# Channel attention: GpSimd adds three key tiles for each sum with ones, and the bf16 parts of the maxima come from two-input additions

## The chip, the cores and the metric

The kernel runs on one core of a Trainium2 chip. The metric is the time of one execution on the device in microseconds (us). Before the change it is 9289.78 us (median of three runs, 9287.57 to 9290.05).

The core has five engines with a queue each: TensorE (PE in the profile; its weight loads are PEld), VectorE (DVE), ScalarE (ACT), GpSimd (POOL), and SyncE (SP), which here only issues DMAs. They meet through semaphores.

## The reference

The input is 32 images of 64 channels and 56 x 56 pixels. Four stages follow each other: window attention with an MLP, two 1x1 convolutions on the low and high part of each image, a mask on the 38 strongest channels, and one self-attention over all 3136 pixels of an image. The change lies in that last stage:

```
q = einsum('oc,bcn->bno', Wq, x)        # 8 channels
k = einsum('oc,bcn->bon', Wk, x)        # 8 channels
v = einsum('oc,bcn->bon', Wv, x)        # 64 channels
attn = softmax(einsum('bno,bom->bnm', q, k), axis=-1)
out  = einsum('bcm,bnm->bcn', v, attn) + x
```

For every query n the softmax needs the largest score over all keys m (it is subtracted ahead of the exponential), the sum of the exponentials (the denominator), and the sum of the exponentials times v (the numerator).

## The kernel before, in words

Two images are worked on together; 16 pairs run through one loop on each engine (`pr`). A pair passes the first three stages and then the self-attention, which takes somewhat over half of the pair's time and in which both images are done side by side.

The self-attention has two passes over the scores. In the first, TensorE forms scores with queries on the partitions in chunks of 128 queries x 448 keys (`score_chunk`, L804), into one of two PSUM banks in turn, and VectorE takes the largest of each row (`largest`, L1152). In the second, the scores are formed again with keys on the partitions, now with the query's maximum taken off within the same matmul.

The second pass runs over 7 blocks of 448 queries (`b`) and in each over 25 tiles of 128 keys (`t`; the last has 64). For each tile:

- TensorE forms the scores of the next tile (`scores3`, L824, eight matmuls in bf16), then one chunk of the first pass, then the numerators of this tile (`numerators`, L835), then further chunks. The chunks of the first pass for later blocks are thus dealt out over the tiles of the second pass by a table (`chunks`): mostly two in a tile, in some tiles three, in tiles 19 and 20 of a block none, and none after tile 20 of block 5. In each pair eight of the tiles with three chunks are tiles that had a denominator step and lose it.
- ScalarE takes the exponential into `p`, a ring of 5 tiles (`weights`, L579). A ring place is free again when the numerators and the sum over it are done.
- GpSimd adds two tiles of `p` into `psum2`, a ring of 3 (L395, one addition for every two tiles; tile 24 is added to the last pair by L400).
- TensorE multiplies `psum2` with ones (`denominators`, L846, four matmuls on four parts of the array) at the tiles that the table `DENS` names, so 12 times in a block; the last of them comes at tile 1 of the next block.

Where a third chunk follows a denominator step in the same tile, that step stands between the second and the third chunk.

Each query's maximum goes into the scores as three bf16 parts. Near the end of block b, after the chunks of tile 18, VectorE makes them for the next block (`maxima_parts`, L1191 to L1196): a negated maximum over the seven chunks, a cast to bf16, the difference, a cast, the difference, a cast. Each of the six instructions waits for the one before it. TensorE then turns them by eight or six small matmuls after the numerators of tile 20 (`shift_rows`, L815), ScalarE copies them out (`shifts`, L569), and only then do the chunks of tile 21 begin. TensorE runs its queue in order: while L815 waits, everything behind it does. The chain runs seven times in a pair, once ahead of the blocks and six times inside them.

The order on each engine is written out by hand in Python loops; there is no scheduler.

Of the kernel before, what the change touches and what calls it, by code (L numbers as in the profile page):

```python
# [58 lines left out]
TILES = -(-N // MT)  # L59
LAST = N - (TILES - 1) * MT  # L60
# [4 lines left out]
QD = BQ // 2  # L65
STEPS = 23
RING = 5
SUMS = TILES // 2
RS = 3
VG = 4  # L70
VGN = -(-TILES // VG)
# [2 lines left out]
AHEAD = 2  # L74
DONE, SHIFTS = 19, 20
SLOTS = TILES - 2
DENS = {5: 0, 6: 1} | {2 * k + 3: k for k in range(2, SUMS - 1)}
LAST_DEN, INVERT, SPREAD = 1, 1, 3


# [97 lines left out]
def program(nc, a, out, pairs=PAIRS):  # L178

    es = ExitStack()  # L180
    with es:
# [46 lines left out]
        vt = sb("vt", [128, TILES, 2 * C])  # L228
        nm2, nm, nr = sb("nm2", [128, TILES, 2, ECN]), sb("nm", [128, TILES, 2]), sb("nr", [128, 2, TILES, 2])
        nmp = sb("nmp", [128, TILES, 2, PARTS], BF16)  # L230
        p = sb("p", [128, RING, 2, BQ])
        psum2 = sb("psum2", [128, RS, 2, BQ])
        ones32, spread = sb("ones32", [128, 32]), sb("spread", [128, 2, 128])
        acc, rs, inv = sb("acc", [128, BQ]), sb("rs", [128, BQ]), sb("inv", [128, QD])

# [18 lines left out]
        s_e, s_m, s_nmp, s_nrow, s_shift = map(sem, ("energy", "energy_max", "max_parts", "shift_mm", "shift"))  # L254
        s_np = sem("max_step")
        s_et, s_p, s_av, s_acc, s_rs, s_on, s_res3 = map(sem, ("energy_t", "p", "av", "sums_out", "inverse", "out_normal", "residual3"))
        s_p2s, s_dn, s_sp = map(sem, ("p_pair_sums", "denominator_mm", "inverse_spread"))

        block = es.enter_context(nc.Block())

# [80 lines left out]
        @block.gpsimd  # L341
        def _(pool):
            for t in (wq[:, :, :, :], wk[:, :, :, :], wv[:, :, :, :], wproj[:, :, :], wfc1[:, :, :], wmag[:, :], wph[:, :, :],
                      wqk[:, :], wv3[:, :], vec[:, :], w1[:, :], w2[:, :], warm[:, :], q[:, :, :], ex[:, :, :, :, :, :],
                      vh[:, :, :, :, :, :]):
                nc.gpsimd.memset(t, 0.0).then_inc(s_zero, 1)
            nc.gpsimd.memset(ones32[:, :], 1.0).then_inc(s_zero, 1)
            nc.gpsimd.memset(vt[:, TILES - 1, :], 0.0).then_inc(s_zero, 1)

            with pool.Fori(0, pairs) as pr:  # L350
                pool.wait_ge(s_ctr, pr * 2 * STRIPS + STRIPS)
                nc.gpsimd.tensor_tensor(x[:, :], x[:, :], vec[:, PB:PB + 1].broadcast_to([128, N]), ALU.add).then_inc(s_xb, 1)
# [26 lines left out]
                for c in range(BOXES):
                    box(c)  # L380
                for c in range(ECN):

                    n1 = pr * ECN + c
                    pool.wait_ge(s_p2, n1 + 1)
                    nc.gpsimd.tensor_tensor(parts[0:32, c % 3, :], rest[0:32, c % 2, :], parts[0:32, c % 3, :], ALU.subtract).then_inc(s_p3, 1)
                    if c + BOXES < ECN:
                        box(c + BOXES)

                for b in range(BLOCKS):
                    t0, k0 = (pr * BLOCKS + b) * TILES, (pr * BLOCKS + b) * SUMS  # L390
                    u0 = (pr * BLOCKS + b) * (SUMS + 1)
                    for kk in range(SUMS):
                        pool.wait_ge(s_p, t0 + 2 * kk + 2)
                        pool.wait_ge(s_dn, k0 + kk - RS + 1) if b > 0 or kk >= RS else pool.wait_ge(s_dn, k0)
                        nc.gpsimd.tensor_tensor(psum2[:, kk % RS, :, :], p[:, 2 * kk % RING, :, :], p[:, (2 * kk + 1) % RING, :, :],  # L395
                                                ALU.add).then_inc(s_p2s, 1)
                    pool.wait_ge(s_p, t0 + TILES)
                    pool.wait_ge(s_p2s, u0 + SUMS)
                    tail = psum2[0:LAST, (SUMS - 1) % RS, :, :]
                    nc.gpsimd.tensor_tensor(tail, tail, p[0:LAST, (TILES - 1) % RING, :, :], ALU.add).then_inc(s_p2s, 1)  # L400


        @block.scalar
        def _(act):
# [9 lines left out]
            with act.Fori(0, pairs) as pr:  # L414
# [156 lines left out]
                def weights(b, t):  # L571

                    n1, m = (pr * BLOCKS + b) * TILES + t, tile_rows(t)
                    act.wait_ge(s_et, n1 + 1)
                    if b > 0 or t >= RING:
                        act.wait_ge(s_av, n1 - RING + 1)
                        b1, t1 = divmod(b * TILES + t - RING, TILES)
                        act.wait_ge(s_p2s, (pr * BLOCKS + b1) * (SUMS + 1) + t1 // 2 + 1)
                    nc.scalar.activation(p[0:m, t % RING, :, :], ps[0:m, bank(b, t):bank(b, t) + 2, 0:BQ], ACT.Exp).then_inc(s_p, 1)  # L579

                def sums_out(b):
# [18 lines left out]
        def _(pe):  # L600
# [11 lines left out]
            with pe.Fori(0, pairs) as pr:  # L612
# [307 lines left out]
        def _(dve):  # L920
            v = nc.vector

            v.memset(kst[0:KP, :, N:TILES * MT], 0.0)
            v.memset(nm2[:, TILES - 1, :, :], 0.0)
            v.memset(kst[KP:KA, :, :], 1.0).then_inc(s_zero, 1)
            dve.wait_ge(s_zero, ZEROED)
            dve.wait_ge(s_w, WEIGHTS_IN)
# [29 lines left out]
            with dve.Fori(0, pairs) as pr:  # L957
# [220 lines left out]
                def maxima_parts(b):  # L1178

                    n0 = pr * BLOCKS + b  # L1180
                    dve.wait_ge(s_m, pr * CH + needed(b))
                    g = slice(first_tiles(b)[0], ENDS[b])
                    chain = [0]

                    def link(ins):

                        chain[0] += 1
                        ins.then_inc(s_np, 1)
                        dve.wait_ge(s_np, n0 * 5 + chain[0])
# [70 lines left out]
```

## Time and profile before

| | us |
|---|---|
| median of three runs | 9289.78 |
| the profiled execution | 9292.71 |
| span in its profile | 9290.9 |
| PE busy | 8025.6 (86%) |
| DVE busy | 5575.8 (60%) |
| ACT busy | 4795.2 (52%) |
| POOL busy | 3947.2 (42%) |
| PE's share of the chain that ended last | 62% |

The busy shares are means over the whole span, in which stages with different limits follow each other. PE's records overlap and their ends are modelled, so the start of one step to the start of the same step a tile later tells more than busy time. The granted clock was 1.00 or 0.99 through most of the self-attention's second pass.

### The profile page before, as it was taken

What the parts mean: (1) busy time and instruction counts of PE and PEld (TensorE: products, weight loads), DVE (VectorE), ACT (ScalarE), POOL (GpSimd) and SP (SyncE); (2) the same over time, 40 slices, a digit from 0 to 9 for tenths busy, and PEclk for the clock granted to TensorE, in tenths of its full rate; (3) what the DMA queues carried; (4) which work ended last, traced back from release to release, by engine and by line L of the source; (5) the groups of instructions that cost most, each with busy time, mean ns of one, the idle gap of its engine ahead of it and who ended that gap; (6) DMA issues with size and microseconds to landing.
All of it is one profiled execution on the core that took longest, in us unless ns stands there. A gap on an engine that the chain in (4) does not pass through costs nothing.

```text
span 9290.9 us, 264319 instructions
## 1 busy us (share of the span) xinstructions
PE 8025.6 (86%) x105962; PEld 3967.0 (43%) x105962; DVE 5575.8 (60%) x9800; ACT 4795.2 (52%) x6549; POOL 3947.2 (42%) x2198
## 2 busy tenths in 40 slices
PE   5888988889888898888979889798897988979889
PEld 3344443434434344443444434444344443444434
DVE  3756747567475674756747566475665756557465
ACT  4454554545545455454554545545455454554545
POOL 1452534525345253452524426244262443625435
PEclk9898999989999898998989989899898998989989
DMA  0000000000000000000000000000000000000000
GB/s 12 9 9 8 2 9 9 9 8 2 16 2 9 8 2 16 2 9 8 2 16 2 9 8 2 15 2 9 8 2 15 2 9 8 2 15 2 9 1 9
DMA packets 14826, 70.65 MB, mean 8 GB/s; under 512 B 8673, under 2 KB 9409, under 8 KB 9409
## 3 DMA queue, kind: packets, MB, share of 16 engines
q1 hardware_dynamic: 13504, 52.37, 1.5%
q8 instruction: 910, 14.91, 0.7%
q14 instruction: 412, 3.37, 0.1%
HBM read 26.67 MB, written 25.69 MB: 6 GB/s over the span
## 4 chain that ended last, share of the span: by engine, by line
PE 62%; DVE 15%; issue 13%; ACT 7%; POOL 3%; DVEq 0%; ACTq 0%; POOLq 0%
PE ps L835 20%; PE ps L804 11%; PE ps L824 9%; DVE nm L1152 5%; PE ps L846 5%; PE ps L738 2%; PE ps L732 2%; DVE ex L981 2%; DVE nmax L972 2%; ACT k L453 2%; PE ps L667 2%; POOL za L375 2%; PE ps L640 1%; PE ps L770 1%; PE ps L645 1%
## 5 line engine op out<-in xcount | busy, mean ns | idle before, releaser
L1152 DVE TENSOR_REDUCE nm<-ps 128x1 f32<-128x448 f32 x5600 | 3349.7, 622 | 1305.9 <-PE ps L804 1286.5
L395 POOL TENSOR_TENSOR psum<-p 128x896 f32<-128x896 f32 x1344 | 2835.0, 2109 | 2393.7 <-ACT p L579 2381.1
L579 ACT ACTIVATE p<-ps 128x896 f32<-128x896 f32 (+1 forms) x2800 | 2566.2, 917 | 2301.4 <-PE ps L824 2217.8
L835 PE MATMUL ps<-p,vt 128*32 128x448 f32 x22400 | 2722.5, 543 | 9.5 <-ACT acc L586 8.9
L804 PE MATMUL ps<-kst,qst 96*32 96x448 bf16 x21952 | 2182.5, 368 | 229.7 <-DVE nm L1152 189.9
L824 PE MATMUL ps<-qst,kst 99*32 99x448 bf16 x21952 | 1696.3, 355 | 11.7 <-ACT qst L569 11.7
L804 PEld LDWEIGHTS ps<-kst,qst 96*32 96x32 bf16 x21952 | 630.0, 95 | 1507.5 <-DVE nm L1152 956.2
L824 PEld LDWEIGHTS ps<-qst,kst 99*32 99x32 bf16 x21952 | 689.2, 97 | 625.5 <-issue 332.6
L835 PEld LDWEIGHTS ps<-p,vt 128*32 128x32 f32 x22400 | 715.4, 110 | 412.4 <-ACT p L579 101.8
L358 POOL TENSOR_TENSOR ex<-ex,rden 128x784 f32<-128x784 f32 x256 | 414.0, 1639 | 1025.6 <-DVE rden L994 1025.6
L846 PE MATMUL ps<-psum,ones 128*32 128x224 f32 x10752 | 805.0, 352 | 36.9 <-POOL psum L400 36.9
L846 PEld LDWEIGHTS ps<-psum,ones 128*32 128x32 f32 x10752 | 365.4, 110 | 517.7 <-issue 375.7
L375 POOL TENSOR_TENSOR za<-za,lowy 128x224 f32<-128x224 f32 x224 | 140.3, 645 | 996.9 <-ACT zr L514 996.9
L1202 DVE RECIPROCAL inv<-ps 128x224 f32<-128x224 f32 x112 | 173.7, 1551 | 645.5 <-PE ps L846 645.5
L972 DVE TENSOR_REDUCE nmax<-ps 128x16 f32<-128x784 f32 x256 | 248.3, 970 | 476.1 <-PE ps L667 476.1
L468 ACT ACTIVATE ex<-ex 128x784 f32<-128x784 f32 x256 | 223.7, 874 | 476.4 <-DVE ex L981 476.4
L667 PE MATMUL ps<-k,q 32*64 32x98 f32 x8192 | 241.5, 273 | 113.5 <-ACT k L453 113.5
L678 PE MATMUL ps<-c_ident,ex 128*128 128x128 f32 x2048 | 290.0, 287 | 55.2 <-ACT pt L472 54.7
L770 PE MATMUL ps<-y,wqk 128*96 128x448 f32 x224 | 140.2, 714 | 213.4 <-DVE y L1145 191.5
L732 PE MATMUL ps<-xc,wfc 128*128 128x392 f32 x512 | 257.6, 594 | 49.9 <-DVE xc L1031 49.9
L502 ACT ACTIVATE hid<-ps,vec 128x392 f32<-128x392 f32 x256 | 148.5, 587 | 278.8 <-PE ps L732 278.6
L667 PEld LDWEIGHTS ps<-k,q 32*64 32x64 f32 x8192 | 196.7, 148 | 216.8 <-issue 216.8
(187 smaller groups left out, 8251.1 us busy)
## 6 DMA issues: line engine op xcount, KB each, us to landing
x<-in_x SPq DMA_DIRECT2D x16, 1568.0 KB, 6.5
out<-y SPq DMA_DIRECT2D x16, 1568.0 KB, 7.0
vec<-in_qkv_b SPq DMA_DIRECT2D x24, 0.1 KB, 1.5
sel<-in_sel SPq DMA_DIRECT2D x1, 144.0 KB, 2.2
spread<-in_spread SPq DMA_DIRECT2D x1, 128.0 KB, 2.2
wproj<-in_proj_w SPq DMA_DIRECT2D x8, 4.0 KB, 1.6
wfc<-in_fc_w SPq DMA_DIRECT2D x3, 32.0 KB, 1.9
wqk<-in_WqT SPq DMA_DIRECT2D x6, 2.0 KB, 1.9
```

Source lines behind the costliest of these rows:

```text
L358: nc.gpsimd.tensor_tensor(probs, probs, rden[:, g, :, :].unsqueeze(3).broadcast_to([128, HP, 2 * DUO, T]), ALU.mult).then_inc(s_pn, 1)
L375: last = nc.gpsimd.tensor_tensor(zs, zs, lows, ALU.add)
L395: nc.gpsimd.tensor_tensor(psum2[:, kk % RS, :, :], p[:, 2 * kk % RING, :, :], p[:, (2 * kk + 1) % RING, :, :], ALU.add).then_inc(s_p2s, 1)
L579: nc.scalar.activation(p[0:m, t % RING, :, :], ps[0:m, bank(b, t):bank(b, t) + 2, 0:BQ], ACT.Exp).then_inc(s_p, 1)
L667: last = mm(ps[TP * (w % 2):TP * (w % 2) + TP, h, d * 2 * T:(d + 1) * 2 * T], q[r, w, :], k[r, :, w, :], start=True, stop=True)
L732: mm(ps[:, 4 + u % 2, 0:SC], wfc1[:, u % 2, :], xc[:, s * SC:s * SC + SC], start=True, stop=True).then_inc(s_f1, 1)
L804: last = mm(ps[r:r + 32, 6 + n % 2, 0:EC], qst[0:KP, i, g * MT + r:g * MT + r + 32], kst[0:KP, i, e * EC:e * EC + EC], start=True, stop=True)
L824: last = mm(ps[r:r + 32, bank(b, t) + i, 0:BQ], kst[:, i, t * MT + r:t * MT + r + 32], qst[:, i, b * BQ:b * BQ + BQ], start=True, stop=True)
L835: last = mm(ps[r:r + 32, 4, 0:BQ], vt[:, t, r:r + 32], p[:, t % RING, r // C, :], start=t == 0, stop=t == TILES - 1)
L846: last = mm(ps[32 * r:32 * r + 32, 5, 0:QD], ones32[:, :], psum2[:, k % RS, r // 2, r % 2 * QD:r % 2 * QD + QD], start=k == 0, stop=k == S ...
L972: v.tensor_reduce(nmax[:, g, :, :], ps[:, 2 * g:2 * g + 2, 0:SC].rearrange("p b (x t) -> p b x t", t=T), X_AXIS, ALU.max, negate=True).the ...
L1152: v.tensor_reduce(nm2[0:m, g, i, e:e + 1], ps[0:m, 6 + n % 2, 0:EC], X_AXIS, ALU.max).then_inc(s_m, 1)
```

## The change

GpSimd now adds three tiles for each sum: the first addition joins tiles 3k and 3k+1 into `psum3`, and a second adds tile 3k+2 in place, after it has waited for the first. A block has 8 sums and 17 additions (8 x 2, and one for tile 24), where it had 12 sums and 13 additions. TensorE multiplies with ones 8 times in a block, at tiles 5, 7, 10, 13, 16, 19 and 22 and at tile 1 of the next block. In `maxima_parts` the three casts become additions of a tile of zeros with bf16 output.

```diff
-SUMS = TILES // 2
+SUMS = TILES // 3
+ADDS = 2 * SUMS + 1
-DENS = {5: 0, 6: 1} | {2 * k + 3: k for k in range(2, SUMS - 1)}
+DENS = {5: 0} | {3 * k + 4: k for k in range(1, SUMS - 1)}
...
+def summed(t):
+    return ADDS if t == TILES - 1 else t // 3 * 2 + max(t % 3, 1)
...
                     for kk in range(SUMS):
-                        pool.wait_ge(s_p, t0 + 2 * kk + 2)
+                        sums = psum3[:, kk % RS, :, :]
+                        pool.wait_ge(s_p, t0 + 3 * kk + 2)
                         pool.wait_ge(s_dn, k0 + kk - RS + 1) if b > 0 or kk >= RS else pool.wait_ge(s_dn, k0)
-                        nc.gpsimd.tensor_tensor(psum2[:, kk % RS, :, :], p[:, 2 * kk % RING, :, :], p[:, (2 * kk + 1) % RING, :, :],
-                                                ALU.add).then_inc(s_p2s, 1)
+                        nc.gpsimd.tensor_tensor(sums, p[:, 3 * kk % RING, :, :], p[:, (3 * kk + 1) % RING, :, :], ALU.add).then_inc(s_p3s, 1)
+                        pool.wait_ge(s_p, t0 + 3 * kk + 3)
+                        pool.wait_ge(s_p3s, u0 + 2 * kk + 1)
+                        nc.gpsimd.tensor_tensor(sums, sums, p[:, (3 * kk + 2) % RING, :, :], ALU.add).then_inc(s_p3s, 1)
...
-                        act.wait_ge(s_p2s, (pr * BLOCKS + b1) * (SUMS + 1) + t1 // 2 + 1)
+                        act.wait_ge(s_p3s, (pr * BLOCKS + b1) * ADDS + summed(t1))
...
-                    pe.wait_ge(s_p2s, n0 * (SUMS + 1) + k + (2 if k == SUMS - 1 else 1))
+                    pe.wait_ge(s_p3s, n0 * ADDS + (ADDS if k == SUMS - 1 else 2 * k + 2))
...
                     link(v.tensor_reduce(nm[:, g, :], nm2[:, g, :, :], X_AXIS, ALU.max, negate=True))
-                    link(v.tensor_copy(nmp[:, g, :, 0], nm[:, g, :]))
+                    link(v.tensor_tensor(nmp[:, g, :, 0], nm[:, g, :], zeros[:, g, :], ALU.add))
                     link(v.tensor_tensor(nr[:, 0, g, :], nm[:, g, :], nmp[:, g, :, 0], ALU.subtract))
-                    link(v.tensor_copy(nmp[:, g, :, 1], nr[:, 0, g, :]))
+                    link(v.tensor_tensor(nmp[:, g, :, 1], nr[:, 0, g, :], zeros[:, g, :], ALU.add))
                     link(v.tensor_tensor(nr[:, 1, g, :], nr[:, 0, g, :], nmp[:, g, :, 1], ALU.subtract))
-                    v.tensor_copy(nmp[:, g, :, 2], nr[:, 1, g, :]).then_inc(s_nmp, 1)
+                    v.tensor_tensor(nmp[:, g, :, 2], nr[:, 1, g, :], zeros[:, g, :], ALU.add).then_inc(s_nmp, 1)
```

How the order on three engines changes is shown at three places. The line numbers of the changed kernel are some ten higher than those of the kernel before.

GpSimd near the end of block 0, before: L395 is one addition of two tiles, here of tiles 16 and 17, 18 and 19, 20 and 21; the other rows compute the numbers that are waited for.

```order
L395 TENSOR_TENSOR psum2<-p 128x896
L393 REGISTER_ALU
L394 REGISTER_ALU
L395 TENSOR_TENSOR psum2<-p 128x896
L393 REGISTER_ALU
L394 REGISTER_ALU
L395 TENSOR_TENSOR psum2<-p 128x896
```

And now: L406 is the second addition for tiles 15 to 17, L403 and L406 then join tiles 18, 19 and 20.

```order
L406 TENSOR_TENSOR psum3<-psum3,p 128x896
L401 REGISTER_ALU
L402 REGISTER_ALU
L403 TENSOR_TENSOR psum3<-p 128x896
L404 REGISTER_ALU
L405 REGISTER_ALU
L406 TENSOR_TENSOR psum3<-psum3,p 128x896
```

Where one addition waited for tiles 18 and 19 and the next for tile 21, the addition for tile 20 now stands directly behind that for 18 and 19.

TensorE in tile 17 of block 0, before: the numerators (L835), the second chunk (L804), a denominator step (L846), the third chunk, the scores of tile 19 (L824), and the first chunk of tile 18.

```order
L835 MATMUL ps<-p,vt 32x448 x4
L800 REGISTER_ALU
L804 MATMUL ps<-kst,qst 32x448 x4
L842 REGISTER_ALU
L846 MATMUL ps<-psum2,ones32 32x224 x4
L800 REGISTER_ALU
L804 MATMUL ps<-kst,qst 32x448 x4
L824 MATMUL ps<-qst,kst 32x448 x8
L800 REGISTER_ALU
L804 MATMUL ps<-kst,qst 32x448 x4
```

And now, with L845 for the numerators, L814 for the chunks and L834 for the scores:

```order
L845 MATMUL ps<-p,vt 32x448 x4
L810 REGISTER_ALU
L814 MATMUL ps<-kst,qst 32x448 x4
L810 REGISTER_ALU
L814 MATMUL ps<-kst,qst 32x448 x4
L834 MATMUL ps<-qst,kst 32x448 x8
L810 REGISTER_ALU
L814 MATMUL ps<-kst,qst 32x448 x4
```

The denominator step has left this tile (it is now at tiles 16 and 19), and the second and third chunk follow each other directly.

VectorE in tile 18 of block 0, before: the last chunk's maximum (L1152) and the chain behind it.

```order
L1152 TENSOR_REDUCE nm2<-ps 128x1
L1191 TENSOR_REDUCE nm<-nm2 128x6
L1189 ISA
L1192 CAST nmp<-nm 128x6
L1189 REGISTER_ALU
L1193 TENSOR_TENSOR nr<-nm,nmp 128x6
L1189 REGISTER_ALU
L1194 CAST nmp<-nr 128x6
L1189 REGISTER_ALU
L1195 TENSOR_TENSOR nr<-nr,nmp 128x6
L1189 REGISTER_ALU
L1196 CAST nmp<-nr 128x6
```

And now:

```order
L1163 TENSOR_REDUCE nm2<-ps 128x1
L1202 TENSOR_REDUCE nm<-nm2 128x6
L1200 ISA
L1203 TENSOR_TENSOR nmp<-nm,zeros 128x6
L1200 REGISTER_ALU
L1204 TENSOR_TENSOR nr<-nm,nmp 128x6
L1200 REGISTER_ALU
L1205 TENSOR_TENSOR nmp<-nr,zeros 128x6
L1200 REGISTER_ALU
L1206 TENSOR_TENSOR nr<-nr,nmp 128x6
L1200 REGISTER_ALU
L1207 TENSOR_TENSOR nmp<-nr,zeros 128x6
```

The chain keeps its place, its length and its order; five of its six instructions now read two tensors.

## Rows read from the trace of the kernel before

**Rows 1.** The page's summary: busy us, share of the span, instructions.

```profile
PE 8025.6 (86%) x105962; PEld 3967.0 (43%) x105962; DVE 5575.8 (60%) x9800; ACT 4795.2 (52%) x6549; POOL 3947.2 (42%) x2198
```

**Rows 2.** Busy time in a stretch of block 0: stretch, length, engines, clock, DMA.

```profile
4935.00:4982.00 47.00, 45.52 (x714) 19.79 (x713) 34.56 (x60) 24.73 (x29) 27.24 (x13) 0.99 0.01 2
```

**Rows 3.** Timeline, TensorE, block 0: start, length, engine, line, operation, tiles.

```profile
4956.42 0.55 PE L824 MATMUL ps<-qst,kst 99*32 99x448 bf16 x8
...
4957.94 0.55 PE L824 MATMUL ps<-qst,kst 99*32 99x448 bf16 x8
...
4959.84 0.55 PE L824 MATMUL ps<-qst,kst 99*32 99x448 bf16 x8
...
4961.54 0.55 PE L824 MATMUL ps<-qst,kst 99*32 99x448 bf16 x8
...
4963.78 0.55 PE L824 MATMUL ps<-qst,kst 99*32 99x448 bf16 x8
```

**Rows 4.** The costliest groups: busy us, mean ns of one | idle before.

```profile
L395 POOL TENSOR_TENSOR psum<-p 128x896 f32<-128x896 f32 x1344 | 2835.0, 2109 | 2393.7 <-ACT p L579 2381.1
...
L846 PE MATMUL ps<-psum,ones 128*32 128x224 f32 x10752 | 805.0, 352 | 36.9 <-POOL psum L400 36.9
```

**Rows 5.** The first cast of the chain: duration in ns, min/median/max.

```profile
L1192 DVE CAST nmp<-nm x112: 178/852/1400, 325.6 to 9233.6; 128x8 bf16<-128x8 f32 x64, 128x6 bf16<-128x6 f32 x48
```

**Rows 6.** Waits between 4935 and 5213 us: us in total, times, longest.

```profile
PE ps L815 <- DVE nmp L1196: 2.0, 6, 0.5
```

**Rows 7.** Timeline, the chain in block 1.

```profile
5017.34 2.09 POOL L395 TENSOR_TENSOR psum<-p 128x896 f32<-128x896 f32 x1 [1.31 <-ACT p L579]
...
5017.89 0.92 ACT L579 ACTIVATE p<-ps 128x896 f32<-128x896 f32 x1 [0.71 <-PE ps L824]
...
5018.76 0.70 DVE L1192 CAST nmp<-nm 128x8 bf16<-128x8 f32 x1
...
5019.50 0.17 DVE L1193 TENSOR_TENSOR nr<-nm,nmp 128x8 f32<-128x8 f32 x1
...
5020.35 0.44 PE L815 MATMUL ps<-ident,nmp 128*3 128x128 bf16 x5 [0.24 <-DVE nmp L1196]
...
5020.56 2.09 POOL L395 TENSOR_TENSOR psum<-p 128x896 f32<-128x896 f32 x1 [1.13 <-ACT p L579]
```

**Rows 8.** Timeline, earlier stage: a two-input DVE operation alone and beside GpSimd.

```profile
5274.63 0.57 DVE L966 TENSOR_TENSOR xc<-xc,lv 128x392 f32<-128x392 f32 x1 [0.27 <-ACT lv L437]
...
5284.90 3.31 POOL L358 TENSOR_TENSOR ex<-ex,rden 128x784 f32<-128x784 f32 x2 [11.30 <-DVE rden L994]
...
5285.85 0.99 DVE L966 TENSOR_TENSOR xc<-xc,lv 128x392 f32<-128x392 f32 x1
```

**Rows 9.** That GpSimd line: duration in ns, min/median/max.

```profile
L358 POOL TENSOR_TENSOR ex<-ex,rden x256: 1514/1519/1848, 107.0 to 8815.7; 128x784 f32<-128x784 f32 x128
```

**Rows 10.** Timeline, end of block 5 and end of block 6.

```profile
5203.05 2.10 POOL L395 TENSOR_TENSOR psum<-p 128x896 f32<-128x896 f32 x1 [1.61 <-ACT p L579]
...
5207.45 0.92 ACT L579 ACTIVATE p<-ps 128x896 f32<-128x896 f32 x1
...
5209.71 2.10 POOL L395 TENSOR_TENSOR psum<-p 128x896 f32<-128x896 f32 x1 [1.64 <-ACT p L579]
...
5211.89 2.08 POOL L400 TENSOR_TENSOR psum<-psum,p 64x896 f32<-64x896 f32 x1
...
5213.93 2.10 POOL L395 TENSOR_TENSOR psum<-p 128x896 f32<-128x896 f32 x1
...
5250.40 0.59 PE L846 MATMUL ps<-psum,ones 128*32 128x224 f32 x8 [2.30 <-POOL psum L400]
```

**Rows 11.** Busy time and granted clock (PEclk, after POOL) in three short stretches.

```profile
4931.00:4933.00 2.00, 1.15 (x12) 0.89 (x16) 0.00 (x0) 1.07 (x2) 0.00 (x0) 0.50 0.00 0
...
4935.00:4937.00 2.00, 2.00 (x28) 0.67 (x27) 0.99 (x2) 0.59 (x2) 1.27 (x1) 0.74 0.03 8
...
5250.40:5251.10 0.70, 0.58 (x8) 0.15 (x8) 0.05 (x1) 0.00 (x0) 0.00 (x0) 1.00 0.00 0
```

More of the change, by code:

```diff
@@ L230, in program @@
         nmp = sb("nmp", [128, TILES, 2, PARTS], BF16)
+        zeros = sb("zeros", [128, TILES, 2])
         p = sb("p", [128, RING, 2, BQ])
-        psum2 = sb("psum2", [128, RS, 2, BQ])
+        psum3 = sb("psum3", [128, RS, 2, BQ])
         ones32, spread = sb("ones32", [128, 32]), sb("spread", [128, 2, 128])
@@ L256, in program @@
         s_et, s_p, s_av, s_acc, s_rs, s_on, s_res3 = map(sem, ("energy_t", "p", "av", "sums_out", "inverse", "out_normal", "residual3"))
-        s_p2s, s_dn, s_sp = map(sem, ("p_pair_sums", "denominator_mm", "inverse_spread"))
+        s_p3s, s_dn, s_sp = map(sem, ("p_sums", "denominator_mm", "inverse_spread"))
         block = es.enter_context(nc.Block())
@@ L390, in _ @@
                     t0, k0 = (pr * BLOCKS + b) * TILES, (pr * BLOCKS + b) * SUMS
-                    u0 = (pr * BLOCKS + b) * (SUMS + 1)
+                    u0 = (pr * BLOCKS + b) * ADDS
                     for kk in range(SUMS):
-                        pool.wait_ge(s_p, t0 + 2 * kk + 2)
+                        sums = psum3[:, kk % RS, :, :]
+                        pool.wait_ge(s_p, t0 + 3 * kk + 2)
                         pool.wait_ge(s_dn, k0 + kk - RS + 1) if b > 0 or kk >= RS else pool.wait_ge(s_dn, k0)
-                        nc.gpsimd.tensor_tensor(psum2[:, kk % RS, :, :], p[:, 2 * kk % RING, :, :], p[:, (2 * kk + 1) % RING, :, :],
-                                                ALU.add).then_inc(s_p2s, 1)
+                        nc.gpsimd.tensor_tensor(sums, p[:, 3 * kk % RING, :, :], p[:, (3 * kk + 1) % RING, :, :], ALU.add).then_inc(s_p3s, 1)
+                        pool.wait_ge(s_p, t0 + 3 * kk + 3)
+                        pool.wait_ge(s_p3s, u0 + 2 * kk + 1)
+                        nc.gpsimd.tensor_tensor(sums, sums, p[:, (3 * kk + 2) % RING, :, :], ALU.add).then_inc(s_p3s, 1)
                     pool.wait_ge(s_p, t0 + TILES)
-                    pool.wait_ge(s_p2s, u0 + SUMS)
-                    tail = psum2[0:LAST, (SUMS - 1) % RS, :, :]
-                    nc.gpsimd.tensor_tensor(tail, tail, p[0:LAST, (TILES - 1) % RING, :, :], ALU.add).then_inc(s_p2s, 1)
+                    pool.wait_ge(s_p3s, u0 + 2 * SUMS)
+                    tail = psum3[0:LAST, (SUMS - 1) % RS, :, :]
+                    nc.gpsimd.tensor_tensor(tail, tail, p[0:LAST, (TILES - 1) % RING, :, :], ALU.add).then_inc(s_p3s, 1)
         @block.scalar
@@ L845, in denominators @@
                     for r in range(4):
-                        last = mm(ps[32 * r:32 * r + 32, 5, 0:QD], ones32[:, :], psum2[:, k % RS, r // 2, r % 2 * QD:r % 2 * QD + QD],
+                        last = mm(ps[32 * r:32 * r + 32, 5, 0:QD], ones32[:, :], psum3[:, k % RS, r // 2, r % 2 * QD:r % 2 * QD + QD],
                                   start=k == 0, stop=k == SUMS - 1)
@@ L924, in _ @@
             v.memset(nm2[:, TILES - 1, :, :], 0.0)
+            v.memset(zeros[:, :, :], 0.0)
             v.memset(kst[KP:KA, :, :], 1.0).then_inc(s_zero, 1)
```

## The prediction

> **What bounds the kernel now.** I read the page's summary first, then the self-attention's second pass by stretches, then its tiles in order of time. TensorE is busy for 86% of the span [rows 1], and in block 0 for 45.5 of 47 us at full clock, while VectorE works 34.6 us and GpSimd 27.2 [rows 2]. So in the blocks TensorE's queue sets the pace, and a step taken out of it is worth its full length, unless its place was cover for something.
>
> The tiles show what a step costs. From one start of the scores (L824) to the next [rows 3]: tile 12 with two chunks 4957.94 - 4956.42 = 1.52 us; tile 13 with two chunks and a denominator step 1.90; tile 14 with three chunks and no such step 1.70; tile 15 with two chunks and the step 2.24. A denominator step is 1.90 - 1.52 = 0.38 us. Tile 15 takes 2.24 - 1.90 = 0.34 us more than tile 13: tile 14's last two chunks follow each other directly, and VectorE's maxima are not through when the next chunk wants its bank. Tile 12 follows tile 11, which has three chunks with the denominator step between them, and shows no such loss. I take 0.35 us for each three-chunk tile that loses its step.
>
> The second place to look is the chain of the maxima. Its first cast takes 178 ns at best and 852 in the median [rows 5]. In block 1 the cast starts at 5018.76, while GpSimd adds tiles 18 and 19 (5017.34 to 5019.43), and ends at 5019.46, just behind it [rows 7]. It is held until GpSimd is done. TensorE waits for the chain: 2.0 us in the six blocks of a pair, 0.33 each [rows 6].
>
> **The change part by part.** Durations are from the profiled execution, 9292.7 us (span 9290.9 and 1.8 around it), 2.9 us over the median of the runs; the sum is made against it and 2.9 taken off at the end.
>
> Denominators. Four of twelve steps go in each block. In blocks 0 to 4 that is 20, and in block 5 three ahead of the chain: 23 x 0.38 = 8.74 us less in a pair. After that GpSimd sets the pace (below), and I count no more.
>
> Lost cover. Eight three-chunk tiles in a pair lose the step between their second and third chunk: 8 x 0.35 = 2.80 us more.
>
> GpSimd's load. An addition takes 2.10 us [rows 4]. A dependent one starts 0.08 us after the one before (5209.71 + 2.10 to 5211.89), an independent one even 0.04 before its end (5211.89 + 2.08 to 5213.93) [rows 10]. So three tiles cost 2.10 + 0.08 + 2.10 - 0.04 = 4.24 us. Three tiles with two chunks and a denominator step last 3 x 1.52 + 0.38 = 4.94 us, so GpSimd keeps up in blocks 0 to 5. A first addition starts 0.16 us after its second tile's exponential (5019.48 + 0.92 to 5020.56) [rows 7], and the second ends 2.10 + 0.08 + 2.10 later; the third tile comes 1.52 us after the second, so the sum is ready 2.9 us behind it. TensorE wants it after two more tiles (3.04 us) and the numerators of the last: no wait there. In block 6 a tile without chunks takes TensorE about 1.52 - 2 x 0.18 = 1.16 us (0.18 is 1.70 - 1.52), three with a denominator step 3.86: there GpSimd is the slower one. Eight threes, the last tile and some 0.1 to the denominators make 8 x 4.24 + 0.04 + 0.08 + 2.08 + 0.1 = 36.2 us, to which I add 0.3 for a residual addition on VectorE that gets between: 36.5. Before, block 6 took 5250.40 - 5213.93 = 36.5 [rows 10]. It gets neither shorter nor longer, but its start moves.
>
> The chain. The casts become additions with two inputs in SBUF, of the same few elements. What such an addition does beside GpSimd is seen in an earlier stage. L966 takes 0.57 us alone, and 0.99 when it starts at 5285.85 while GpSimd's L358 runs (two from 5284.90, the first to about 5286.41): it ends 0.43 us after that, about its bare work, and the second L358 is longer in turn (3.31 us for two, at 1.51 each alone) [rows 8, 9]. The two-input operation was held to the end of GpSimd's, then GpSimd waited for it. So the new first addition is held as the cast was. The Trainium skill states it as a rule (SBUF — State Buffer, section SBUF: two separate sides): VectorE and GpSimd share a port pair, a VectorE operation with two SBUF inputs takes it too, and the loser is blocked for the whole instruction. The trace agrees with its 0.99 against 0.57 us.
>
> What differs is what GpSimd does next. Before, it had nothing to do until 5020.56, and the five other links ran in the gap. Now the addition for tile 20 stands directly behind: its exponential is there at 5017.89 + 0.92 = 5018.81 [rows 7], so it starts at 5019.43 + 0.08 = 5019.51 and runs to 5021.61. The second link starts at 5019.50 and the third 0.2 us later. Either the second or the third meets GpSimd at work and is held to 5021.64. From the start of the second link to TensorE's L815 it is 5020.35 - 5019.50 = 0.85 us, with 0.17 of it the second link: TensorE gets on at 5021.64 + 0.68 = 5022.3 if the second is held, 0.2 us less if the third is. That is 1.97 or 1.77 us later than before; I take 1.9. GpSimd's next sum needs tile 22, which lies behind L815 in TensorE's queue, so the chain is held once more and not twice. Behind L815 wait the scores of tile 22 and all that follows, and ScalarE's shifts. Nothing covers it: TensorE was waiting there already. The bounds are 0.33 us less (no hold, TensorE's wait gone) and 1.97 us more.
>
> In blocks 0 to 4 this is 5 x 1.9 = 9.50 us. In block 5 it comes in as block 6's late start. Addition 18 and 19 ends at 5205.15 and that for tile 20 at 5207.33; exponential 22 starts 1.9 later than 5207.45 and ends at 5210.27 [rows 10]. Then GpSimd adds 21 and 22 from 5210.43, 23 from 5212.60, tile 24 from 5214.78 to 5216.86, and begins block 6 at 5216.82 instead of 5213.93: 2.89 us.
>
> Sum for a pair: -8.74 + 2.80 + 9.50 + 2.89 = 6.45 us, and for 16 pairs 103 us. 9292.7 + 103 - 2.9 = 9393 us, 1.1% slower.
>
> **The rivals.** First, the additions aren't held by GpSimd. By the Trainium skill (Advanced Engine Details and Errata, section Mode Summary) VectorE and GpSimd interfere in VectorE's two-port modes, and a float32 tensor_tensor has none (VectorE: DVE Perf Modes, section Why tensor_tensor can't do 2×_2P or 4×). For it speaks only that the two-input links of the chain took their 0.17 us [rows 7], and none met GpSimd at work; L966 speaks against. Then TensorE's wait goes: 5 x -0.33 = -1.65. Block 6 starts after exponential 22 (5208.37 - 0.33), three additions and the last tile at 5214.59, 0.66 late. -8.74 + 2.80 - 1.65 + 0.66 = -6.93 a pair: 9292.7 - 111 - 2.9 = 9179 us.
>
> Second, the first link is held but the rest get ahead of the next GpSimd addition, as L966 got between two L358; it decides if VectorE's request, 0.2 us after the last, always comes first. The chain is as long as before and block 6 starts at 5214.92, 0.99 late: -8.74 + 2.80 + 0.99 = -4.95 a pair, 9211 us. Against it: a GpSimd addition that waits needs one free moment, and each link holds the port for a few elements only.
>
> Third, TensorE's longer idle time of some 2.2 us in each block lets its clock fall. At the end of a pair it stayed at 1.00 after 2.30 us of waiting [rows 10, 11], which speaks against. After a fall the engine ran at 0.50 (1.2 GHz) from its restart at about 4931.9 to 4936.0 [rows 11], which loses 2 us; 96 times 2 is 192, so 9585 us.
>
> Fourth, the denominator steps give nothing back, because VectorE's maxima (34.6 of 47 us) set the pace once they are gone. Then neither the 8.74 nor the 2.80 count: 12.39 a pair, 9488 us.
>
> **How the numbers follow.** Forecast 0.71, first rival 0.12, second 0.08, third 0.05, fourth 0.03; 0.01 is left. The forecast's own range is 9363 to 9430: the hold between 1.77 and 1.97, and 2 us a pair for the rest. The range that should hold the time 8 times in 10 takes in both faster rivals: 9165 to 9440. A measurement of this kernel tells about 0.2% (19 us) from no change. Slower by more than that: forecast, third and fourth, less a little for a smaller hold, 0.75; faster 0.21; within it 0.04.
>
> **What would show it.** In the profile after: L856, the denominators, with two thirds of the matmuls of L846; tiles of two chunks still 1.52 us apart; the first link L1203 with a median of some 0.85 us, and L1204 or L1205 at about 2 us beside it; waits of PE at L825 of some 2.2 us in each block, near 13 us a pair against 2.0; block 6 about as long as before. The forecast is wrong if L1203 takes 170 ns next to a running addition (first rival), if only L1203 is long (second), or if the granted clock falls after L825 (third).

## The result, and the profile after

The changed kernel takes 9476.31 us (median of four runs, 9472.27 to 9484.33), against 9288.88 (9287.57 to 9290.05) before: 1.0203 times as long, 95% interval 1.0185 to 1.0221. That is 187 us more, where 103 were forecast. The profiled execution took 9484.33, its span 9482.5. The mean granted clock of its span is 0.914, and was 0.929.

The page's summary, and three of the costliest groups (busy us, mean ns of one | idle before, releaser):

```profile
PE 8023.1 (85%) x102378; PEld 3861.5 (41%) x102378; DVE 5729.2 (60%) x9801; ACT 4800.7 (51%) x6549; POOL 4879.5 (51%) x2646
...
L403 POOL TENSOR_TENSOR psum<-p 128x896 f32<-128x896 f32 x896 | 1881.4, 2100 | 1386.5 <-ACT p L589 1386.0
L406 POOL TENSOR_TENSOR psum<-psum,p 128x896 f32<-128x896 f32 x896 | 1892.1, 2112 | 231.7 <-ACT p L589 174.1
...
L856 PE MATMUL ps<-psum,ones 128*32 128x224 f32 x7168 | 536.6, 361 | 58.8 <-POOL psum L410 54.9
```

Beside [rows 1, 4]: TensorE has 3584 matmuls fewer, all of them denominators (7168 for 10752), and they take 268 us less. Yet PE's busy time is the same, 8023.1 for 8025.6: its other work has become longer by as much. GpSimd is busy 932 us longer, and its additions cost the 2.10 us each that they cost before.

The five links of the chain behind its reduction, duration in ns as min/median/max:

```profile
L1203 DVE TENSOR_TENSOR nmp<-nm,zeros x112: 173/745/1052, 327.1 to 9421.7; 128x8 bf16<-128x8 f32 x64, 128x6 bf16<-128x6 f32 x48
L1204 DVE TENSOR_TENSOR nr<-nm,nmp x112: 165/167/172, 327.3 to 9422.4; 128x8 f32<-128x8 f32 x64, 128x6 f32<-128x6 f32 x48
L1205 DVE TENSOR_TENSOR nmp<-nr,zeros x112: 173/1941/1951, 327.5 to 9422.6; 128x8 bf16<-128x8 f32 x64, 128x6 bf16<-128x6 f32 x48
L1206 DVE TENSOR_TENSOR nr<-nr,nmp x112: 165/167/170, 327.8 to 9424.6; 128x8 f32<-128x8 f32 x64, 128x6 f32<-128x6 f32 x48
L1207 DVE TENSOR_TENSOR nmp<-nr,zeros x112: 171/173/179, 328.0 to 9424.8; 128x8 bf16<-128x8 f32 x64, 128x6 bf16<-128x6 f32 x48
```

The first link takes 745 ns in the median, held as the first cast was (852) [rows 5]. The third link takes 1.94 us, in the median and nearly at the most. The second, fourth and fifth are not held: none takes more than 179 ns. What the hold costs stands in the waits of TensorE over the whole span (us in total, times, longest), after:

```profile
PE ps L825 <- DVE nmp L1207: 224.5, 112, 2.1
```

and before:

```profile
PE ps L815 <- DVE nmp L1196: 65.8, 112, 2.1
```

Of either sum 33.6 us belong to the 16 chains ahead of the blocks (the experiment yield1, below, leaves these alone and has 33.6 in 16 times). The 96 waits inside the blocks have grown from 0.335 us to 1.99.

One such place in the timeline of after, in block 3 of a pair (start, length, engine, line, operation, tiles, wait before it):

```profile
5208.64 2.12 POOL L403 TENSOR_TENSOR psum<-p 128x896 f32<-128x896 f32 x1 [0.64 <-ACT p L589]
...
5210.07 0.73 DVE L1203 TENSOR_TENSOR nmp<-nm,zeros 128x8 bf16<-128x8 f32 x1
...
5210.84 0.17 DVE L1204 TENSOR_TENSOR nr<-nm,nmp 128x8 f32<-128x8 f32 x1
...
5210.84 2.11 POOL L406 TENSOR_TENSOR psum<-psum,p 128x896 f32<-128x896 f32 x1
...
5211.04 1.95 DVE L1205 TENSOR_TENSOR nmp<-nr,zeros 128x8 bf16<-128x8 f32 x1
...
5213.02 0.17 DVE L1206 TENSOR_TENSOR nr<-nr,nmp 128x8 f32<-128x8 f32 x1
...
5213.45 0.44 PE L825 MATMUL ps<-ident,nmp 128*3 128x128 bf16 x5 [2.03 <-DVE nmp L1207]
```

L1203 ends 0.04 us after the addition of tiles 18 and 19 (5208.64 + 2.12 = 5210.76). L1204 and the addition of tile 20 start together at 5210.84, and L1204 takes its bare 0.17 us. L1205 comes 0.2 us into that addition and ends at 5212.99, 0.04 after it. TensorE has waited 2.03 us.

What follows shows in stretches of 1 us at this place (stretch, length, then busy time of PE, PEld, DVE, ACT and POOL with their instructions, granted clock, DMA):

```profile
5212.00:5213.00 1.00, 0.00 (x0) 0.00 (x0) 0.99 (x1) 0.00 (x0) 0.96 (x1) 1.00 0.00 0
5213.00:5214.00 1.00, 0.55 (x15) 0.55 (x16) 0.34 (x2) 0.12 (x1) 0.00 (x0) 1.00 0.00 0
5214.00:5215.00 1.00, 0.51 (x10) 0.00 (x1) 0.00 (x0) 0.98 (x3) 0.00 (x0) 0.63 0.00 0
5215.00:5216.00 1.00, 1.00 (x8) 0.44 (x12) 0.38 (x1) 0.89 (x1) 0.00 (x0) 0.50 0.00 0
...
5220.00:5221.00 1.00, 1.00 (x20) 0.42 (x14) 0.53 (x1) 0.00 (x0) 1.00 (x1) 0.50 0.00 0
5221.00:5222.00 1.00, 1.00 (x21) 0.54 (x17) 0.28 (x2) 0.40 (x1) 0.47 (x1) 0.96 0.00 0
```

While TensorE waits, and when it resumes at 5213.45, the clock stands at 1.00. About 0.8 us later it falls to 0.50 (1.2 of 2.4 GHz) and stays there until about 5221. From the chain of each block to the next, 96 times in all, after has 69 such falls, with 270 us at 0.50 in all, 3.9 each; before has none. The time from TensorE's start behind the wait to the fall is not the same everywhere: it goes from nothing (0.06 us ahead of the start) to 2.1 us, with 1.2 in the median. The stretch from the second chain of a pair to the end of block 5 has a mean clock of 0.97 after:

```profile
5066.00:5321.00 255.00, 234.11 (x3463) 108.72 (x3459) 183.29 (x302) 129.36 (x150) 189.30 (x91) 0.97 0.01 2
```

and of 1.00 before:

```profile
4969.00:5215.00 246.00, 235.95 (x3650) 114.42 (x3646) 174.26 (x302) 129.75 (x151) 146.71 (x70) 1.00 0.01 2
```

To compare kernels I cut the second pass at two kinds of instruction: the start of each chain's first reduction (C) and of each block's reciprocal (R). The means over 16 pairs, in us, with two experiments from below:

| stretch | before | after | fill | yield2 |
|---|---|---|---|---|
| first chain to block 0's chain | 40.78 | 39.94 | 40.30 | 40.34 |
| block 0: chain to reciprocal | 15.28 | 16.92 | 16.00 | 14.21 |
| blocks 1 to 4: reciprocal to chain, sum | 131.24 | 128.74 | 128.75 | 128.75 |
| blocks 1 to 4: chain to reciprocal, sum | 55.10 | 66.06 | 60.81 | 53.59 |
| block 5: reciprocal to chain | 32.62 | 31.82 | 31.82 | 31.81 |
| block 5: chain to reciprocal | 11.64 | 13.87 | 13.27 | 11.48 |
| block 6 | 35.57 | 36.57 | 36.56 | 36.68 |
| the whole second pass | 322.24 | 333.93 | 327.50 | 316.86 |

After loses 11.69 us a pair, 187 in 16: all of it lies here. What is left of the span scatters between kernels that are alike there (4129 to 4157 us), so differences of whole times below some 20 us are not read as an effect of the second pass. Within it the first stretch alone scatters from 39.94 to 40.34 between after, casts3, yield2 and fill, whose instructions are alike there.

### The profile page after: what moved, and what is told of

It is laid out like the page before. It is cut to its first block, busy times and chain, and to the rows that moved or that the text cites. A ratio compares the mean times of both kernels' runs of the same rounds, so it can differ in the third digit from the quotient of the medians.

```text
span 9482.5 us, 258384 instructions
## 1 busy us (share of the span) xinstructions
PE 8023.1 (85%) x102378; PEld 3861.5 (41%) x102378; DVE 5729.2 (60%) x9801; ACT 4800.7 (51%) x6549; POOL 4879.5 (51%) x2646
## 4 chain that ended last, share of the span: by engine, by line
PE 55%; DVE 17%; issue 16%; ACT 7%; POOL 4%; DVEq 0%; POOLq 0%; ACTq 0%
PE ps L845 18%; PE ps L814 11%; PE ps L834 7%; DVE nm L1163 6%; PE ps L856 2%; PE ps L748 2%; PE ps L742 2%; DVE nmp L1205 2%; DVE ex L992 2%; DVE nmax L983 2%; PE ps L677 2%; ACT k L463 2%; POOL za L382 1%; PE ps L650 1%; PE ps L780 1%
## 5 line engine op out<-in xcount | busy, mean ns | idle before, releaser
L845 PE MATMUL ps<-p,vt 128*32 128x448 f32 x22400 | 2800.1, 556 | 14.5 <-ACT acc L596 7.9
L403 POOL TENSOR_TENSOR psum<-p 128x896 f32<-128x896 f32 x896 | 1881.4, 2100 | 1386.5 <-ACT p L589 1386.0
L814 PE MATMUL ps<-kst,qst 96*32 96x448 bf16 x21952 | 2184.9, 373 | 246.8 <-DVE nm L1163 213.3
L406 POOL TENSOR_TENSOR psum<-psum,p 128x896 f32<-128x896 f32 x896 | 1892.1, 2112 | 231.7 <-ACT p L589 174.1
L834 PE MATMUL ps<-qst,kst 99*32 99x448 bf16 x21952 | 1733.4, 361 | 11.8 <-ACT qst L579 11.8
L814 PEld LDWEIGHTS ps<-kst,qst 96*32 96x32 bf16 x21952 | 631.4, 96 | 1620.9 <-DVE nm L1163 1096.4
L834 PEld LDWEIGHTS ps<-qst,kst 99*32 99x32 bf16 x21952 | 699.0, 99 | 713.8 <-issue 396.3
L845 PEld LDWEIGHTS ps<-p,vt 128*32 128x32 f32 x22400 | 716.9, 112 | 446.2 <-ACT p L589 125.4
L856 PE MATMUL ps<-psum,ones 128*32 128x224 f32 x7168 | 536.6, 361 | 58.8 <-POOL psum L410 54.9
L856 PEld LDWEIGHTS ps<-psum,ones 128*32 128x32 f32 x7168 | 231.5, 112 | 423.1 <-issue 243.5
L392 POOL TENSOR_TENSOR parts<-rest,parts 32x448 bf16<-32x448 f32 x112 | 114.6, 1023 | 368.8 <-ACT parts L552 368.8
```

The source lines that it names most:

```text
L403: nc.gpsimd.tensor_tensor(sums, p[:, 3 * kk % RING, :, :], p[:, (3 * kk + 1) % RING, :, :], ALU.add).then_inc(s_p3s, 1)
L406: nc.gpsimd.tensor_tensor(sums, sums, p[:, (3 * kk + 2) % RING, :, :], ALU.add).then_inc(s_p3s, 1)
L814: last = mm(ps[r:r + 32, 6 + n % 2, 0:EC], qst[0:KP, i, g * MT + r:g * MT + r + 32], kst[0:KP, i, e * EC:e * EC + EC], start=True, stop=True)
L834: last = mm(ps[r:r + 32, bank(b, t) + i, 0:BQ], kst[:, i, t * MT + r:t * MT + r + 32], qst[:, i, b * BQ:b * BQ + BQ], start=True, stop=True)
L845: last = mm(ps[r:r + 32, 4, 0:BQ], vt[:, t, r:r + 32], p[:, t % RING, r // C, :], start=t == 0, stop=t == TILES - 1)
```

## The experiments

Nine kernels ran. Diffs are against the changed kernel where nothing else is said.

**casts3: the casts are back, sums of three stay.** Theory: the third link is held by the addition of tile 20. Rival: only a link with two SBUF inputs is held, a cast isn't.

```diff
-v.tensor_tensor(nmp[:, g, :, 0], nm[:, g, :], zeros[:, g, :], ALU.add)
+v.tensor_copy(nmp[:, g, :, 0], nm[:, g, :])
...
```

> The sums of three with ones and nothing else: the three casts of the kernel before stand again in the chain. If the port is what holds the chain, a cast is held like an addition: the first link to the end of the sum of tiles 18 and 19, the third by nearly 2 us beside the addition of tile 20, and the time is that of the changed kernel, 9476 us within 15. If the additions of zeros are the culprit and casts get through, the third cast takes 0.18 us and the time is near 9211.

Measured 9479.16 us, ratio to before 1.0206 (1.0189 to 1.0223). The third link, now a cast:

```profile
L1205 DVE CAST nmp<-nr x112: 178/1946/1955, 327.1 to 9415.6; 128x8 bf16<-128x8 f32 x64, 128x6 bf16<-128x6 f32 x48
```

A cast and a two-input addition are held alike, and the clock falls here too, 76 times in the 96 blocks. The loss comes with the sums of three.

**adds2: the kernel before, with additions for casts.** This is the other half of the change alone.

```diff
-v.tensor_copy(nmp[:, g, :, 0], nm[:, g, :])
+v.tensor_tensor(nmp[:, g, :, 0], nm[:, g, :], zeros[:, g, :], ALU.add)
...
```

> The additions of zeros and nothing else: GpSimd adds two tiles for each sum as before. If an addition and a cast are held alike, the first link keeps its median of some 0.8 us, no later link meets GpSimd at work, and the time is 9289 us within 10. If additions are not held as long as casts, TensorE's wait for the chain goes: 96 x 0.33 = 32 us less, 9257.

Measured 9306.99 us, ratio 1.0019 (1.0010 to 1.0029). The first link:

```profile
L1194 DVE TENSOR_TENSOR nmp<-nm,zeros x112: 173/855/1397, 326.9 to 9257.8; 128x8 bf16<-128x8 f32 x64, 128x6 bf16<-128x6 f32 x48
```

It is the cast's 852 ns again [rows 5]. The second pass takes 322.36 us for 322.24, so the additions cost nothing there. The whole time is 18 us longer and so outside the 10 us expected. The two traced spans differ by 24.2 us, of which 22.3 lie outside the second pass, where no instruction of the loop was changed; before's trace has 1179 us at a clock of 0.50 there and this one 1236. I take it for scatter between builds, which is not shown.

**yield2: the addition of tile 20 waits for the chain.**

```diff
+if kk == 6 and b + 1 < BLOCKS:
+    pool.wait_ge(s_nmp, pr * BLOCKS + b + 2)
 pool.wait_ge(s_p, t0 + 3 * kk + 3)
...
 nc.gpsimd.tensor_tensor(sums, sums, p[:, (3 * kk + 2) % RING, :, :], ALU.add)
```

> The changed kernel, but GpSimd's second addition for tiles 18 to 20 also waits until the chain of the maxima is done. Theory: the hold of the third link is the cause, and the clock's falls follow from TensorE's longer idle time. Then the chain is as long as before, TensorE waits some 0.3 us for it, the granted clock stays at 1.00 in the blocks, and the time is that of the second rival, 9211 us within 20. Rival: the 83 us over the forecast come from something else in the sums of three (GpSimd's load, lost cover): then about 9211 + 83 = 9294.

Measured 9195.40 us, ratio 0.9891 (0.9875 to 0.9908). The third link is free:

```profile
L1207 DVE TENSOR_TENSOR nmp<-nr,zeros x112: 171/176/182, 326.1 to 9143.8; 128x8 bf16<-128x8 f32 x64, 128x6 bf16<-128x6 f32 x48
```

The clock doesn't fall in any block, and the same stretch as above takes 240 us in place of 255:

```profile
4934.00:5174.00 240.00, 229.32 (x3482) 106.09 (x3478) 172.38 (x302) 130.11 (x151) 189.35 (x91) 1.00 0.01 2
```

The addition of tile 20 starts 1.09 us after the end of the one before it, where it was 0.08. One GpSimd addition moved by 1 us turns a loss of 187 us into a gain of 93. So the place of the addition of tile 20 is the cause. This run doesn't tell the held link from the clock, since both went.

**fill: TensorE works while the chain is held.** It does matmuls that nobody reads: five times the eight matmuls of the scores of tile 20, into a bank that is free then. The hold stays, only TensorE's idle time goes.

```diff
+FILL = 5
...
+for d in range(FILL if b > 0 else 0):
+    for i in range(2):
+        for r in range(0, MT, 32):
+            mm(ps[r:r + 32, bank(b - 1, SHIFTS) + i, 0:BQ], kst[:, i, SHIFTS * MT + r:SHIFTS * MT + r + 32],
+               qst[:, i, (b - 1) * BQ:b * BQ], start=True, stop=True)
 pe.wait_ge(s_nmp, n1 + 1)
```

> The changed kernel, but ahead of its wait for the chain TensorE repeats the scores of tile 20 five times (1.9 us, into a free bank; nobody reads them). The chain is held as in the changed kernel. If the 83 us over the forecast are the clock's falls after the idle time, the clock now stays at 1.00 in the blocks and the time is 9393 us within 15. If they are anything else, the time stays at 9476 or goes above it.

Measured 9383.27 us, ratio 1.0100 (1.0083 to 1.0117): 93 us faster than the changed kernel, by doing more work. The third link is held as in the changed kernel:

```profile
L1211 DVE TENSOR_TENSOR nmp<-nr,zeros x112: 173/1973/2003, 327.5 to 9325.1; 128x8 bf16<-128x8 f32 x64, 128x6 bf16<-128x6 f32 x48
...
5016.00:5267.00 251.00, 240.93 (x3724) 113.12 (x3716) 183.49 (x303) 129.77 (x151) 189.84 (x91) 1.00 0.01 2
```

In the second row, the same stretch as above, the clock is 1.00. This separates the two: the hold with the rest of the change costs 327.50 - 322.24 = 5.26 us a pair (84 us), and the falls of the clock cost 333.93 - 327.50 = 6.43 a pair (103 us), 1.1 for each block. By the stretches from chain to reciprocal alone, without the scatter of the first stretch, the falls cost 6.77 (108 us).

The trace of after says the same by itself. In blocks 1 to 4 the way from chain to reciprocal takes 15.15 us in the mean of the 15 blocks without a fall (15.07 to 15.26), as in fill (15.20); it takes 16.61 in the 39 with a shorter fall and 18.19 in the ten whose fall lasts nearly 7 us.

**yield1: the whole last sum before tile 21 waits.** The same wait stands ahead of the first addition, that of tiles 18 and 19.

```diff
 for kk in range(SUMS):
+    if kk == 6 and b + 1 < BLOCKS:
+        pool.wait_ge(s_nmp, pr * BLOCKS + b + 2)
     pool.wait_ge(s_p, t0 + 3 * kk + 2)
```

> The changed kernel, but GpSimd's first addition for tiles 18 to 20 (and so the second, too) waits until the chain of the maxima is done. Theory of the port: no link is held, all six take about 0.2 us, TensorE does not wait at the chain, and the time is that of the first rival, 9179 us within 20. Rival: the sums now come too late for the denominator step at tile 22 or for the ring, and what TensorE gains at the chain it waits there: 9211 or more.

Measured 9214.24 us, ratio 0.9921 (0.9904 to 0.9937): not the 9179 us expected of the port alone, but near the rival's 9211, though the place is another than it named. The wait has moved to GpSimd, and TensorE's is left only ahead of the blocks:

```profile
POOL psum L405 <- DVE nmp L1209: 324.2, 96, 3.9
...
PE ps L827 <- DVE nmp L1209: 33.6, 16, 2.1
```

No link is held, yet the second pass takes 316.97 us, as in yield2 (316.86). What each of blocks 0 to 4 gains (0.1 to 0.2) block 5 gives back: GpSimd is late there, and from its chain to its reciprocal 12.84 us go by for 11.48. So a free first link gives nothing on balance when GpSimd pays for it. The medians of the two kernels differ by 19 us; their traced spans differ by 9.7, of which 1.8 lie in the second pass.

**onelink: each link reads one tensor, and GpSimd doesn't wait.** If what is held are operations with two SBUF inputs and casts, reductions should pass. The rounding to bf16 is a maximum over one element, the difference a sum over two or three elements of one tile. That makes eight links for six.

```diff
+def one(dst, src, negate=False):
+    return v.tensor_reduce(dst, src.unsqueeze(3), X_AXIS, ALU.max, negate=negate)
...
-link(v.tensor_tensor(nmp[:, g, :, 0], nm[:, g, :], zeros[:, g, :], ALU.add))
-link(v.tensor_tensor(nr[:, 0, g, :], nm[:, g, :], nmp[:, g, :, 0], ALU.subtract))
...
+link(one(nmp[:, g, :, 0], nw[:, g, :, 0]))
+link(one(nw[:, g, :, 1], nmp[:, g, :, 0], True))
+link(v.tensor_reduce(nr[:, 0, g, :], nw[:, g, :, 0:2], X_AXIS, ALU.add))
...
```

> The changed kernel, but the chain is made of eight reductions with one input each in place of the additions and subtractions with two (rounding as a maximum over one element, a difference as a sum over two or three). GpSimd is not asked to wait. If two inputs in SBUF are what makes a VectorE operation wait for GpSimd, no link is held, the chain lasts 8 x 0.21 = 1.7 us, TensorE waits about 0.2 us, and the time is 9179 to 9211. If any VectorE operation that reads and writes SBUF is held, the time stays near 9476.

Measured 9205.18 us, ratio 0.9910 (0.9893 to 0.9926). Five of the eight links:

```profile
L1203 DVE TENSOR_REDUCE nmp<-nw x112: 164/169/177, 326.2 to 9145.6; 128x8 bf16<-128x8 f32 x64, 128x6 bf16<-128x6 f32 x48
...
L1203 DVE TENSOR_REDUCE nmp<-nr x224: 166/170/175, 326.8 to 9146.8; 128x8 bf16<-128x8 f32 x64, 128x6 bf16<-128x6 f32 x48
...
L1203 DVE TENSOR_REDUCE nw<-nmp x224: 160/164/176, 326.4 to 9146.4; 128x8 f32<-128x8 bf16 x64, 128x6 f32<-128x6 bf16 x48
```

They take at most 177 ns, beside the same additions of GpSimd; of the other three links the first, over seven maxima, takes at most 215 and the sums at most 179. So it is the form of the link that lets GpSimd hold it. By the Trainium skill (SBUF — State Buffer, section SBUF: two separate sides) a VectorE operation in a two-port mode or with two SBUF inputs shares an exclusive lock with a GpSimd operation that reads SBUF, and whoever starts first has it for the whole instruction. The trace of after agrees with it in the 1941 ns of L1205, which starts 0.18 to 0.20 us behind the addition of tile 20, and in L1204, which starts 7 to 21 ns ahead of it in all 96 blocks and is not held. That the addition then waited for L1204 doesn't show: it takes 2.10 us in the median there, as elsewhere.

**beforeyield: the kernel before, whose addition of tiles 18 and 19 waits for the chain.** How much of the gain does this wait give without sums of three?

```diff
+if kk == 9 and b + 1 < BLOCKS:
+    pool.wait_ge(s_nmp, pr * BLOCKS + b + 2)
 pool.wait_ge(s_p, t0 + 2 * kk + 2)
```

> The kernel before, but GpSimd's addition of tiles 18 and 19 waits until the chain of the maxima is done. If the hold of the first cast is what TensorE waited for there, its 0.33 us in each of 96 chains go: 9289 - 32 = 9257 us. If that wait was the chain's own length, 9289.

Measured 9277.63 us, ratio 0.9987 (0.9977 to 0.9996). The first cast is free:

```profile
L1194 DVE CAST nmp<-nm x112: 173/178/182, 325.6 to 9212.1; 128x8 bf16<-128x8 f32 x64, 128x6 bf16<-128x6 f32 x48
```

The second pass takes 320.63 us, 1.61 less a pair (26 us), most of the 32 expected; the whole time lies between the two that were expected. yield1 makes GpSimd wait in the same way with sums of three, and its second pass is 3.66 us a pair shorter still (59 us). So of the gain in yield1's second pass (5.27 a pair, 84 us) most belongs to the sums of three, once they don't hold the chain.

**best: yield1, with the denominators where they cover the third chunk.** In after, nine tiles of a pair with three chunks lost the step between their last two, and one (tile 22 of block 0) gained one. Here the table names tiles with three chunks first: the nine have it back, and three more get one.

```diff
-DENS = {5: 0} | {3 * k + 4: k for k in range(1, SUMS - 1)}
...
+DENS[0] = {5: 0, 8: 1, 11: 2, 14: 3, 17: 4, 19: 5, 22: 6}
+DENS[1] = {6: 0, 9: 1, 12: 2, 15: 3, 17: 4, 19: 5, 22: 6}
+for b in range(2, 6):
+    DENS[b] = {5: 0, 7: 1, 11: 2, 13: 3, 16: 4, 19: 5, 22: 6}
```

> As the kernel in which the first addition for tiles 18 to 20 waits for the chain, and with the denominator steps put into tiles with three chunks where a sum is ready: in block 0 at 5, 8, 11, 14, 17, 19, 22, in block 1 at 6, 9, 12, 15, 17, 19, 22, in blocks 2 to 5 at 11 in place of 10. Twelve more three-chunk tiles in a pair have the step between their second and third chunk. Theory of the cover: 12 x 0.35 x 16 = 67 us under that kernel, near 9112. If the loss behind such tiles comes from something else, the two are alike.

Measured 9142.85 us, ratio 0.9839 (0.9823 to 0.9856), 71 us less than yield1, where 67 were expected. The second pass falls from 316.97 to 313.11 us, 3.86 a pair (62 us). A step in the right place is thus cover, as the prediction had it, and this kernel beats both.

**best2: the chain of onelink with that table.**

> The chain of eight one-input reductions and the denominator steps in the tiles with three chunks, and no wait of GpSimd for the chain. In the kernel where GpSimd waits, block 6 starts later, since the sums of block 5's end come late (1.4 us a pair more from the last chain to the reciprocal behind it than with one-input links). Theory: without that wait the second pass of a pair is some 0.8 us shorter than in that kernel, 13 us in all, so near 9130. Rival: the longer chain (eight links) lets TensorE wait after all, and the two are alike or this one is slower than 9143.

Measured 9150.17 us, ratio 0.9852 (0.9836 to 0.9869). The 9130 us of the theory did not come; the time is near best's, as the rival had it. The second pass takes 312.94 us, as in best (313.11). Block 5 is shorter by the 1.5 us that GpSimd no longer waits (11.32 for 12.85), but the first stretch is longer by 1.21 (40.10 for 38.89), with the longer chain ahead of the blocks.

## Why the prediction was wrong

The direction, the chain's hold and its place were as forecast. The size was not: 187 us where 103 stood, and the range ended at 9440. What failed is the step that left TensorE's clock at 1.00: the sum had no term for it, and it cost 103 us. Step by step, with fill as the measure where the clock is kept apart:

- **Denominators and lost cover**: right. Nine tiles lose their step, not eight; tile 22 of block 0 gains one, so the 8 of the sum is right as the balance. By 0.38 us for a step and 0.35 for a lost cover, a block up to its chain becomes 0.44 us shorter in block 0 (3 steps, 2 covers), 0.09 in block 1 (3 and 3) and 0.79 in blocks 2 to 5 (3 and 1). The table gives 0.48 for the first, and 0.80 for block 5 (32.62 to 31.82); blocks 1 to 4 together give 2.49, where 0.09 + 3 x 0.79 is 2.46. The fourth rival falls with it.
- **The chain's hold**: right in its place, high in its price where TensorE had waited longer before. The first link waits for the sum of tiles 18 and 19, the second slips through, the third waits for the addition of tile 20, and TensorE for them: the 1.77 us of that branch against 1.65 by the waits (1.99 - 0.335). In blocks 1 to 4 the wait grew by 1.76 us (0.25 to 2.02), in block 0 by 1.42 (0.43 to 1.85) and in block 5 by 1.46 (0.56 to 2.02). From a chain to the reciprocal the forecast was 1.9 - 0.38 = 1.52 us more; fill has 5.71 in blocks 1 to 4, 1.43 each. In block 0, which gains a cover at tile 22, it was 1.17, and fill has 0.72, which fits the shorter growth of the wait there (1.42 - 0.38 - 0.35 = 0.69). The first and second rival fall: L1205 was held, in all blocks.
- **Block 6**: nearly right. GpSimd paces it, its threes 4.25 us apart for 4.24 forecast. In fill block 5's end and block 6 cost 1.63 + 0.99 = 2.62 us for 2.89. Two starts in block 6 of after:

```profile
5343.13 2.11 POOL L403 TENSOR_TENSOR psum<-p 128x896 f32<-128x896 f32 x1
...
5347.38 2.10 POOL L403 TENSOR_TENSOR psum<-p 128x896 f32<-128x896 f32 x1
```

- **The clock**: the step that failed. The third rival, that TensorE's idle time of some 2 us lets its clock fall, had a chance of 0.05, because the clock "stayed at 1.00 after 2.30 us of waiting" [rows 10, 11]. That row, 5250.40 to 5251.10, ends 0.7 us after the wait, while 54 of the 69 falls in after come later than that. Further on in the trace of before:

```profile
5251.10:5251.60 0.50, 0.00 (x0) 0.00 (x0) 0.50 (x1) 0.00 (x0) 0.00 (x0) 1.00 0.00 0
...
5253.00:5253.40 0.40, 0.40 (x4) 0.34 (x2) 0.00 (x0) 0.00 (x0) 0.00 (x0) 1.00 0.00 0
5253.40:5253.80 0.40, 0.35 (x2) 0.00 (x0) 0.00 (x0) 0.00 (x0) 0.00 (x0) 0.61 0.14 41
5253.80:5256.30 2.50, 0.00 (x0) 0.00 (x0) 1.25 (x2) 0.00 (x0) 0.00 (x0) 0.50 0.19 79
```

The clock goes to 0.61 and to 0.50 here, 3 us after the end of the wait: the very place cited against the rival shows a fall. A second pause of TensorE (5251.1 to 5252.6) lies between, so the fall can't be put to the first wait alone; but the place was no evidence that a wait of 2.30 us leaves the clock at 1.00. The rival's own price was too high, since it took 2 us a block for all 96: 69 blocks show a fall, and the price spread over all of them is 1.1 us.

Forecast and rival were not alternatives but came together: fill's 84 us for the forecast's 103, and the clock's 103 on top. A wait forecast to become six times longer should have been followed to what TensorE's clock does in the microseconds behind such a wait, and the forecast's range widened by that.

Why 27 of the 96 waits are not followed by a fall was not settled.

## What to carry to other kernels

When a change makes TensorE wait for 2 us or so where it never did, read the granted clock for several microseconds past the end of such a wait elsewhere in the trace, not only at its end, and count the slow stretch into the price. A short chain on VectorE that others wait for should not stand beside a GpSimd operation it can be held by: let that operation wait for the chain, or write the links as reductions of one tensor. And a step taken out of a full queue is worth its length only where it was not cover; put what remains where it still covers something.

## What the runs showed of the hardware that I had not expected

- The clock of TensorE mostly falls only after it has resumed: in the place shown it was 1.00 through 2.03 us of idle time and about 0.8 us beyond, then 0.50 for nearly 7 us. The 69 falls come between the resumption and 2.1 us behind it and last 3.9 us in the mean. Matmuls whose result nobody reads, in the idle time, kept it at 1.00 in every block and won 93 us.
- Of two links that follow each other behind a GpSimd addition, the first, which started 7 to 21 ns ahead of the next addition, took its bare 0.17 us, and the second, 0.2 us later, was held for 1.94 us. Both were so in all 96 chains inside the blocks (165 to 172 ns, and 1935 to 1951).
